# Rewriting the mixture-of-experts part behind an attention layer: first layer norm moved forward, routing by two values, experts between the fallback chunks

### Which function is being tuned?

```python
x = layernorm(x + attention(x, w_qkv, w_out))
probs = softmax(xf @ Wr); scores, experts = top_k(probs, 2); scores /= scores.sum(-1)
y_fb = gelu(xf @ fw1 + fb1) @ fw2 + fb2
for e in range(8):
    assign = experts == e
    eligible = assign.any(-1) & ~fb_mask
    rank = cumsum(eligible) - 1
    keep = eligible & (rank < CAP);  overflow = eligible & ~keep
    fb_mask |= overflow;  y = where(overflow, y_fb, y)
    idx = nonzero(keep, size=CAP)
    y_e = gelu(xf[idx] @ W1[e] + b1[e]) @ W2[e] + b2[e]
    y = y.at[idx].add(y_e * w_e[idx] * valid)
x = layernorm(x + y)
```

### Which lines change?

- Attention: LN1 of sequences 0 to 14 is done there. POOL takes the variance to the power of -0.5; DVE normalises in the last sequence's steps. The last sequence is handed over as `attn_last` and finished in the feed-forward block.
- Routing: the top-2 choice runs by groups of four chunks; two PSUM banks take turns for the ranks, and the strict upper triangle makes the ranks; only two values are inverted, in bf16, with no product on POOL.
- The weights of all experts stand in 8 extra columns of `z`, whose rows (136 values) go to HBM after the routing and are gathered with the weights.
- 6 fallback chunks run before the experts and 10 behind them. Their bias and mask move to DVE.
- LN2 goes chunk by chunk, its root again by POOL's power; all output is stored by rows of 512 B.

```diff
+        def root(b):                                   # attention, POOL
...
+            nc.gpsimd.tensor_tensor(rstd[:, ts], moments[:, ts, 1], minus_half[:, :], ALU.pow).then_inc(rstd_done, 1)
...
+                if b == BATCH - 1 and u >= DRAIN:      # attention, DVE
+                    first_norm(u - DRAIN)
...
-NV = 6
-EARLY = 12
+NV = 2
+ROW = E + EXP
+EARLY = 6
...
+        sp.wait_ge(w_ready, 1)
+        for k in range(CHUNKS):
+            sp.dma_start(x1_view[:, tiles_of(k), :], z[:, tiles_of(k), :]).then_inc(x1_out, 16)
...
-            nc.gpsimd.tensor_tensor(hot[:, :, :, 3:NV], hot[:, :, :, 0:1].to_broadcast([P, ONE_HOT, SLOT_TILES, PARTS]),
-                                    learn[c][:, t0:t0 + ONE_HOT, 2:].unsqueeze(2).to_broadcast([P, ONE_HOT, SLOT_TILES, PARTS]),
-                                    ALU.mult).then_inc(hot_w_done, 1)
...
+        def root(k):                                   # feed-forward, POOL
+            ts = tiles_of(k)
+            pool.wait_ge(aggr2_done, k + 1)
+            nc.gpsimd.tensor_scalar(veps[:, ts], moments[:, ts, 1], EPS, None, ALU.add).then_inc(veps_done, 1)
+            pool.wait_ge(veps_done, k + 1)
+            nc.gpsimd.tensor_tensor(rstd[:, ts], veps[:, ts], minus_half[:, :], ALU.pow).then_inc(rstd2_done, 1)
...
+        for k in range(CHUNKS):                        # PE
+            chunk_T(k)
+            g = (k - WAYS) // WAYS
+            if g >= 0 and k % WAYS == 0:
+                router(g)
+            if g >= 0 and k % WAYS == 2:
+                back(g)
...
+        for e in range(EXP):                           # DVE
+            step(vec.tensor_tensor(elig[e % 2][:, :], assign[:, :, e], free[:, :], ALU.mult))
+            vec.tensor_tensor_scan(before[e % 2][:, :], elig[e % 2][:, :], zeros[:, :], 0.0, ALU.add, ALU.add
+                                   ).then_inc(elig_done, 1)
+            if e > 0:
+                slots_of(e - 1)
...
             dve.wait_ge(rank_wr, e + 1)
+            step(vec.scalar_tensor_tensor(over_e[:, :], rank_bank(e), float(CAP), elig[e % 2][:, :], ALU.is_gt, ALU.mult))
+            step(vec.tensor_tensor(free[:, :], free[:, :], over_e[:, :], ALU.subtract))
...
+            vec.tensor_tensor(is_hi[n % 2][:, :, :], hi, slot_hi[:, :].unsqueeze(1).to_broadcast([P, ONE_HOT, SLOT_TILES]),
                               ALU.is_equal).then_inc(hi_done, 1)
             vec.tensor_tensor(one_lo[n % 2], lo, slot_lo[:, :].unsqueeze(1).to_broadcast([P, ONE_HOT, P]), ALU.is_equal)
             dve.wait_ge(hi_done, n + 1)
-            vec.tensor_tensor(hot[:, :, :, 1:3], hot[:, :, :, 0:1].to_broadcast([P, ONE_HOT, SLOT_TILES, 2]),
-                              learn[c][:, ts, 0:2].unsqueeze(2).to_broadcast([P, ONE_HOT, SLOT_TILES, 2]),
-                              ALU.mult).then_inc(hot_done, 1)
+            vec.tensor_tensor(one_hi[n % 2][:, :, :, :], is_hi[n % 2][:, :, :].unsqueeze(2).to_broadcast([P, ONE_HOT, NV, SLOT_TILES]),
+                              token_b[:, ts, :].unsqueeze(3).to_broadcast([P, ONE_HOT, NV, SLOT_TILES]), ALU.mult
+                              ).then_inc(hot_done, 1)
+            if n == 0:
+                step(vec.tensor_tensor(dense[:, :, :], dense[:, :, :], zc[:, :, :], ALU.add))
+                vec.tensor_tensor(z[:, :, E:ROW], dense[:, :, :], each(free[:, :]), ALU.mult).then_inc(w_ready, 1)
...
+        def late_y(k):
+
+            dve.wait_ge(y_rd, k + 1)
+            yb = y_fb[:, tiles_of(k), :]
+            step(vec.tensor_tensor(yb, yb, fb2[:, :].unsqueeze(1).to_broadcast([P, ST, E]), ALU.add))
+            step(vec.tensor_tensor(yb, yb, over[:, tiles_of(k)].unsqueeze(2).to_broadcast([P, ST, E]), ALU.mult))
...
+        for k in range(EARLY, EARLY + WAITING):
+            late_y(k)
+        for k in range(CHUNKS):
+            if k >= EARLY + WAITING:
+                late_y(k)
+            if k >= EARLY:
+                add_late(k)
+            statistics(k)
+            if k > 0:
+                scale_and_shift(k - 1)
+        scale_and_shift(CHUNKS - 1)
```

More of the change, by code:

```diff
@@ L739, in _ @@
         normalise(BATCH - 1, 1, NG - 1, spare_bank)
[L741 to L751, removed]
+        first_norm(BATCH - 2)
 TILES = BATCH * S // P
@@ L816, in feed_forward @@
     y_fb = sb("y_fb", [P, TILES, E])
-    gathered = sb("gathered", [P, SLOT_TILES, E])
-    gatheredT = sb("gatheredT", [P, SLOT_TILES, P])
+    gathered = sb("gathered", [P, SLOT_TILES, ROW])
+    gatheredT = sb("gatheredT", [P, 2, ET, P])
     logits = sb("logits", [P, TILES, EXP])
-    r8 = [sb(f"r8_{i}", [P, TILES, EXP]) for i in range(4)]
-    zc, oh1, oh2, slot_of = r8
+    r8 = [sb(f"r8_{i}", [P, TILES, EXP]) for i in range(6)]
+    zc, oh1, oh2, slot_of, assign, dense = r8
     cand = logits
-    m1, e2, sum8, den, free, elig, before, keep = (sb(f"r1_{i}", [P, TILES]) for i in range(8))
@@ L824, in feed_forward @@
[L824 to L829, removed]
+    m1, e2, sum8, den, free, keep, over_e, zeros, over, free_new = (sb(f"r1_{i}", [P, TILES]) for i in range(10))
+    elig = [sb(f"elig{i}", [P, TILES], BF16) for i in range(2)]
+    before = [sb(f"before{i}", [P, TILES], BF16) for i in range(2)]
@@ L837, in feed_forward @@
[L837 to L843, removed]
+    is_hi = [sb(f"is_hi{i}", [P, ONE_HOT, SLOT_TILES], BF16) for i in range(2)]
+    one_hi = [sb(f"one_hi{i}", [P, ONE_HOT, NV, SLOT_TILES], BF16) for i in range(2)]
@@ L1019, in _ @@
                 gather(e + AHEAD)
-        for n, (first, end) in enumerate(NORMS):
-            for k in LATE_AT.get(n, ()):
-                add_fb2(k)
-            pool.wait_ge(shift2_done, n + 1)
-            for k in range(first, end):
-                for tile in range(k * ST + NORM_TILES, (k + 1) * ST):
-                    last = nc.gpsimd.tensor_scalar(result[:, tile, :], sums[:, tile, :], rstd[:, tile:tile + 1],
-                                                   shift2[:, tile:tile + 1], ALU.mult, ALU.add)
-                last.then_inc(out_ready2, 1)
+        def root(k):
[4 more added lines that the diff above has]
+            nc.gpsimd.tensor_tensor(rstd[:, ts], veps[:, ts], minus_half[:, :], ALU.pow).then_inc(rstd2_done, 1)
@@ new lines, in normalise @@
+        def normalise(k):
+            pool.wait_ge(shift2_done, k + 1)
+            for tile in range(k * ST + NORM_TILES, (k + 1) * ST):
+                last = nc.gpsimd.tensor_scalar(result[:, tile, :], z[:, tile, 0:E], rstd[:, tile:tile + 1],
+                                               shift2[:, tile:tile + 1], ALU.mult, ALU.add)
+            last.then_inc(out_ready2, 1)
+        for k in range(CHUNKS):
+            root(k)
+            if k > 0:
+                normalise(k - 1)
+        normalise(CHUNKS - 1)
@@ L1032, in _ @@
     @block.tensor
     def _(pe):
-        def ranks(e):
-            pe.wait_ge(elig_done, e + 1)
-            nc.tensor.matmul(rank_ps[:, 0:TILES], upto[:, :], elig_b[:, :], start=True, stop=False)
-            nc.tensor.matmul(rank_ps[:, 0:TILES], ones[:, :], before_b[:, :], start=False, stop=True).then_inc(rank_wr, 1)
-        def hots(n):
-            pe.wait_ge(hot_done, n + 1)
-            pe.wait_ge(hot_w_done, n + 1)
-            for j in range(ONE_HOT):
-                mm = nc.tensor.matmul(hot_ps, one_lo[n % 2][:, j, :], one_hi[n % 2][:, j, :, :].rearrange("p t v -> p (t v)"),
-                                      start=(n == 0 and j == 0), stop=(n == NHOT - 1 and j == ONE_HOT - 1))
-            mm.then_inc(hot_used, 1)
@@ L1097, in back @@
             mm.then_inc(lg_wr, 1)
-        pieces = [(layer1, 0), (layer1, 1), (layer2, 0), (layer1, 2)]
-        for g in range(GROUPS):
-            k = g * WAYS
-            product, chunk = pieces[g]
-            for j in range(WAYS):
-                chunk_T(k + j)
-                if product is layer2 and j == 0:
-                    pe.wait_ge(ld_fb, N_FB)
-                if product is layer1 and j == 0:
-                    pe.wait_ge(tr_rd, chunk + 1)
-                product(chunk, [j])
-                if j == 1 and g > 0:
-                    back(g - 1)
-            router(g)
@@ L1114, in _, with ranks @@
-        for half in (0, 1):
-            layer2(1, HALVES[half])
-            if half == 0:
-                back(GROUPS - 1)
-        pe.wait_ge(consts, 1)
-        for k in range(2, EARLY):
-            for half in range(4):
-                step = 4 * k + half
-                if half >= 2:
-                    layer2(k, HALVES[half - 2])
+        def ranks(e):
+            pe.wait_ge(elig_done, e + 1)
+            nc.tensor.matmul(rank_bank(e), upto_less[:, :], elig[e % 2][:, :], start=True, stop=False)
+            nc.tensor.matmul(rank_bank(e), ones[:, :], before[e % 2][:, :], start=False, stop=True).then_inc(rank_wr, 1)
@@ new lines, in hots, with layer1 @@
+        def hots(n):
+            pe.wait_ge(hot_done, n + 1)
+            for j in range(ONE_HOT):
```

(188 more changed lines are left out.)

370 lines of the change are left out of this document (164 added, 206 removed).

### What does the profiler show before the change?

One profiled execution on the slowest core, in us unless ns is written; L12 is line 12 of the kernel. 1 busy time (PEld: TensorE's weight loads), 2 busy tenths in 40 slices (PEclk: granted clock), 3 DMA queues, 4 the chain that ended last, 5 costly groups with the idle time before them and its releaser, 6 DMA issues. The chain is left out here.

```text
span 1114.8 us, 19633 instructions
## 1 busy us (share of the span) xinstructions
PE 1009.0 (91%) x7032; PEld 392.7 (35%) x7032; DVE 868.9 (78%) x1855; ACT 741.3 (66%) x1415; POOL 297.7 (27%) x281
## 2 busy tenths in 40 slices
PE   4799999999999999999999999999996986679870
PEld 1123333233333323233333333333223664468660
DVE  3798898989889898988989898898915489973126
ACT  2057888788788887878887787887785542124335
POOL 4102213030321303032130303110001115768655
PEclk9999999999999999999999999999998999899895
DMA  4814352533435253443535344251003900033246
GB/s 128 223 49 140 85 150 74 128 117 76 139 77 152 75 132 102 92 139 70 153 76 138 106 87 139 62 148 28 11 2 95 291 1 1 1 107 61 26 111 207
DMA packets 100141, 111.41 MB, mean 100 GB/s; under 512 B 14160, under 2 KB 84048, under 8 KB 100048
## 3 DMA queue, kind: packets, MB, share of 16 engines
q1 hardware_dynamic: 95056, 103.37, 34.7%
q0 software_dynamic: 4992, 6.82, 3.2%
HBM read 57.53 MB, written 51.84 MB: 98 GB/s over the span
## 5 line engine op out<-in xcount | busy, mean ns | idle before, releaser
L637 DVE TENSOR_REDUCE neg_max<-max_ps 128x1 f32<-128x512 f32 x1024 | 656.8, 679 | 103.0 <-PE max_ps L395 100.5
L521 ACT ACTIVATE probs<-ring_ps 128x512 f32<-128x512 f32 x1024 | 545.6, 600 | 140.1 <-PE ring_ps L413 139.9
L395 PE MATMUL max_ps<-k_main,q_main 64*128 64x512 bf16 x1024 | 387.7, 393 | 13.3 <-DMA k_tail<-qk_rows 6.8
L413 PE MATMUL ring_ps<-q_tail,k_tail 64*128 64x512 bf16 x1024 | 316.2, 378 | 0.7 <-DMA q_tail<-max_part 0.7
L403 PE MATMUL ring_ps<-q_main,k_main 64*128 64x512 bf16 x1024 | 311.7, 382 | 1.5 <-ACT probs L521 0.6
L424 PE MATMUL pv_ps<-probs,v_ones 128*32 128x512 f32 x2048 | 272.7, 605 | 0.8 <-ACT probs L521 0.8
L403 PEld LDWEIGHTS ring_ps<-q_main,k_main 64*128 64x128 bf16 x1024 | 67.1, 94 | 274.0 <-ACT probs L521 231.3
L289 POOL CAST part<-whole 128x512 bf16<-128x512 f32 x28 | 17.0, 608 | 548.9 <-ACT whole L537 548.9
L395 PEld LDWEIGHTS max_ps<-k_main,q_main 64*128 64x128 bf16 x1024 | 95.8, 94 | 125.5 <-DVE neg_max L637 71.1
L413 PEld LDWEIGHTS ring_ps<-q_tail,k_tail 64*128 64x128 bf16 x1024 | 95.4, 95 | 10.8 <-DMA q_tail<-max_part 1.2
L1208 ACT ACTIVATE hidden<-h_ps,fb_sb 128x512 f32<-128x512 f32 x64 | 43.7, 688 | 46.3 <-PE h_ps L1054 46.2
(11 more groups left out here) (168 smaller groups left out, 910.5 us busy)
## 6 DMA issues: line engine op xcount, KB each, us to landing
qk_rows<-part SPq DMA_DIRECT2D x96, 384.0 KB, 3.9
q_main<-qk_rows SPq DMA_DIRECT2D x64, 256.0 KB
k_main<-qk_rows SPq DMA_DIRECT2D x64, 256.0 KB
x_stage<-in_L_attn_x POOLq DMA_DIRECT2D x16, 256.0 KB, 4.4
z<-in_L_attn_x SPq DMA_DIRECT2D x16, 256.0 KB, 5.2
x_rows<-z SPq DMA_DIRECT2D x16, 256.0 KB, 2.6
sum_rows<-z SPq DMA_DIRECT2D x16, 256.0 KB, 2.9
z<-sum_rows SPq DMA_DIRECT2D x16, 256.0 KB, 5.5
```

Source lines behind the costliest of these rows:

```text
L395: nc.tensor.matmul(max_ps[:, n % BANKS, :], q_main[c][rows, pair, t * P:(t + 1) * P], k_main[c][rows, pair, :], start=True, stop=True).the ...
L413: nc.tensor.matmul(exp_bank(n), k_tail[c][rows_of(j % 2), 2 * g + j // 2, t * P:(t + 1) * P], q_tail[c][rows_of(j % 2), 2 * g + j // 2, :] ...
L521: nc.scalar.activation(probs[u % 2][:, j, :], exp_bank(n), ACT.Exp, scale=SCALE).then_inc(exp_done, 1)
L637: nc.vector.tensor_reduce(neg_max[pair // HP][:, parity_of(slot), pair % HP, t:t + 1], max_ps[:, n % BANKS, :], AX.X, ALU.max, negate=True ...
```

### How fast was the old version?

| | us |
|---|---|
| median of 3 runs | 1117.4 (1114.75 to 1117.55) |
| time of the profiled execution | 1116.6 |
| its span in the trace | 1114.8 |
| last attention output copied (ACT L564 ends) | 846.35 |
| first transpose of the feed-forward block (PE L1079) | 850.83 |
| PE, DVE, ACT, POOL busy, whole span | 1009.0, 868.9, 741.3, 297.7 |
| PE, DVE, POOL busy in 930 to 950 | 11.76, 20.00, 13.25 |
| PE, DVE, POOL busy in 1090 to 1115 | 0.00, 15.02, 16.26 |

### What was expected?

The prediction took the kernel's feed-forward part as phases one after another on different engines: 31 (front) + 28 (one-hots) + 4 (gathers) - 15 (tail) = 48 us less, so 1069 us, range 1048 to 1087.

### What happened to the run time?

The edit saved 3.3% of the run time.

The kernel takes 1079.2 us (median of 4 runs, 1077.44 to 1080.43) against 1116.72 us before in the same comparison. The ratio is 0.9665 with an interval of 0.9646 to 0.9685: 37.5 us less. The prediction was 1069 us, with a range of 1048 to 1087. The profiled execution has a span of 1076.9 us, 37.9 us less than before.

What follows compares the result with a forecast made beforehand.

Steps and rivals of the forecast that it cites:

- The front, up to the first one-hot: Feed-forward start, first copy to first one-hot, 73.5 us before: about 31 us saved.
- The shorter end of attention: End of attention, ahead of the feed-forward block's first copy: 3 us saved, counted in the front.
- The transposes without LN1 and without three fallback chunks: Front, until the top-2 choice: copies and last hop take some 17 us, where 33 stood.
- Three quarters of the top-2 choice beside the copies: Front: twelve top-2 steps of 0.70 us move under the copies, 5 us saved.
- The ranks and what stands behind them: Front, after top-2: alternating banks and fewer DVE steps save perhaps 5 us, two shorter step lists 2 us.
- A one-hot round: One-hot phase: 3.8 us a round with contiguous bf16 tiles; eight rounds and the row numbers take 35 us, 28 saved.
- the gathers follow the row numbers at once: One-hots to first gather: no wait counted after the row numbers; 62.7 us becomes 35 us, 28 saved.
- The gathers: Gather phase, 26.6 us before: three bias adds, about 4 us, go.
- The scatters: Scatter phase up to the tail: its 63.8 us stay as they are.
- ten late chunks fit beneath the scatters: Scatter phase: ten late fallback chunks fit beneath its 63.8 us.
- The tail: Kernel end, 36 us before: VectorE's added adds, biases and masks at about 0.70 us an operation cost 15 us more.
- The feared way to be slower: Tail: GpSimd's power takes some 6 us per four columns, about 60 us more, giving 1130 us; slower 0.04.

### Why was the prediction nearly right, and where it was 10 us short?

**The main cause of the 37.5 us** is that the first gather starts 52.8 us earlier in the trace: 30.7 us are won up to the first one-hot, 22.1 us from there to the first gather. Two runs bear on this. Taking GpSimd's product of three weight parts out of the old kernel's one-hot rounds, with the tiles and VectorE's instructions as they were, brought it from 1117.7 to 1100.0 us, 17.7 us less. Putting LN1 of fifteen sequences back into the new kernel's feed-forward block brought it from 1079.2 to 1094.8 us, 15.6 us more. The second figure holds only once three fallback chunks are out of the front as well: in the old kernel LN1 ran beside TensorE's transposes and those chunks, and VectorE sat idle for 15.8 us behind it, so moving LN1 alone could hardly have paid there. At the other end the tail, from the first load of the summed rows to the last store, gave 17.2 us back.

**The front, up to the first one-hot, was said to save 31 us and saved 30.7 us, and nearly so part by part.** The shorter end of attention was priced at 3 us and gave 5.1 us (first copy at 846.88 instead of 851.98 us). The transposes without LN1 and without three fallback chunks were priced at 16 us and gave 15.1 us: ScalarE copied the last logits 16.8 us after its first copy, against 17 us predicted, and the last group of top-2 steps began 1.3 us later, because VectorE was still at the third. Three quarters of the top-2 choice beside the copies were priced at 5 us and gave 4.5 us. The ranks and what stands behind them were priced at 7 us and gave 6.0 us, with a gap of 4.1 us left in which VectorE waited for ScalarE's exponentials. So the reasoning held, but by little: in this front ScalarE's copies and VectorE's steps end within 1.3 us of each other, and the prediction had priced only the copies. With LN1 put back VectorE was busy 23.27 of the first 24 us of the block, and the kernel took 15.6 us longer. The removed fallback chunks were not put back in any run.

**A one-hot round, priced at 3.8 us, took 3.54 us.** The ground given for it was right too: VectorE's 768-element product took 3.27 us because GpSimd multiplied beside it. Without GpSimd's product the same instruction on the same tile took 1.58 us, and 1.08 us in the new kernel, whose tiles are contiguous. The Trainium skill says so too ("GPSIMD Engine Reference", section 1, Specifications): the two engines share their SBUF interfaces, and a VectorE instruction with two SBUF inputs contends with GpSimd. The traces agree, by 3270 against 1581 ns for VectorE and by 17.67 us against twice 1.27 us for GpSimd's bias adds.

**The step that failed first was that the gathers follow the row numbers at once.** The prediction took 28 us off between the first one-hot and the first gather; 22.1 us came. The row numbers were ready after 34.0 us, against 35 us predicted, and then the gathers waited 6.5 us for the sixth fallback chunk's bias add in GpSimd's queue. The prediction had charged that queue for the adds between the gathers and gave no time to those ahead of them, although the sixth chunk's second layer was placed so that TensorE ended it after the last one-hot round. Row numbers and first gather fell together in the old kernel, so the old rows did not show it. With that add moved behind the second expert's gathers, these started 7.1 us earlier but the scatters only 2.5 us: a gather slowed from 0.98 to 4.32 us beside VectorE's adds took 3.3 us, and the moved add 1.3 us.

**The gathers (4 us saved) were right.** The scatters, said to stay, took 1.8 us longer until the first load. With three of four products of the late chunks' second layer left out on TensorE this went away (62.9 us, as before the change), so by these traces it is a price of the ten late chunks; by what way was not followed.

**The tail, said to cost 15 us more by VectorE's passes, cost 17.2 us more, and for another reason.** With VectorE nearly the only limit, that is with GpSimd's half of the last step and three quarters of the late second layers left out, the tail takes 45.6 us, 8.5 us longer than the old one of 37.1 us. The 15 us were the 22 new passes at 0.70 us, with nothing taken off for the four chunks' adds of the old tail (1.1 to 1.3 us each, about 5 us). What the prediction left out is that GpSimd's roots and tiles now stand between VectorE's chunks. In the first ten of 16 chunks VectorE waited eight times for GpSimd's root, since a chunk keeps GpSimd busy for 2.2 to 2.7 us (a root of 1.04 us, a small add, two tiles) and VectorE for less; behind the last one it waited 2.0 us, 7.4 us in all. In the last six, where VectorE adds, biases and masks, both are full: a chunk takes 3.59 us, against 3.42 us without GpSimd's tiles, and beside VectorE's work GpSimd's two tiles stretch from 0.88 to 1.85 us and its small add from 0.23 to 0.65 us. The mis-sized term is therefore the added cost of the tail: 15 us forecast on VectorE, measured 17.2 us, of which 8.5 us are VectorE's and 8.7 us came off with GpSimd's half and three quarters of the late second layers left out, 2.5 us with the first alone and none with the second alone. That the term came within 2.2 us is in part luck: VectorE's share was set too high and GpSimd's waits were left out.

**That ten late chunks fit beneath the scatters was wrong.** A chunk takes TensorE 7.0 us, so ten take 70 us, and they begin only when the experts are through there; the last one's copy came at 1062.1 us, 39.5 us after the first load had been issued. The new kernel's chain of waits runs through them: from 978 to 1023.5 us it stands on TensorE's experts and the first four late chunks, whose last result VectorE finishes before the first statistics (chain of waits, kernel after):

```profile
1019.90 3.58 PE rank_ps L1093 x32
...
1023.51 0.59 ACT y_fb L1206
1024.20 0.70 DVE y_fb L1420
```

There they are nearly level with the loads, which were issued at 1022.63 us: with three of four late second-layer products left out, the tail was as long as before, 54.3 us, and only the stretch of the scatters shrank by 1.9 us. But in the tail they stood 2.5 us behind GpSimd, and with GpSimd's half left out alone they became the limit.

**The feared way to be slower did not come.** GpSimd's power on four columns takes 1.04 us and not 6 us. It still is the longest single instruction that a chunk puts on that engine.

Of the missing 10 us, 6 are the gathers' wait, 2 the tail and 2 the scatters.

### What carries over to other kernels?

When a phase gets shorter, look at everything that stands in the queue of the engine which starts the next one: work that used to be done in time can now be what it waits for. Price a helper's small instruction together with what the other engine does beside it: GpSimd and VectorE stretched each other's instructions here from a fifth (0.68 to 0.82 us) to thirteenfold (1.27 to 16.4 us). A load taken off an engine is worth only what the next engine leaves: LN1 lay beneath TensorE's work while the fallback chunks stood beside it and was worth 15.6 us without them, and in the tail of 54.3 us one cut left 51.8 us and two left 45.6 us.

### What did the runs show of the hardware?

- VectorE and GpSimd slow each other in both ways. GpSimd's two bias adds, 1.27 us each when alone, did not end before VectorE's one-hot rounds did, 17.67 us later, while the rounds themselves kept 3.54 us. Beside GpSimd's product over 1152 elements (4.18 us), on the other hand, VectorE's 768 elements took 3.53 us instead of 1.45 us in seven of eight rounds, and ended 1.3 us after GpSimd's, about the time that it takes alone, as if it had waited for the other's end. In the eighth round it was the other way round: VectorE's took 1.44 us and GpSimd's 5.45 us. What decides between the two was not tried.
- A gather's issue took 4.32 us instead of 0.98 us while VectorE did 20 scaled adds of 128 by 128; the one just ahead of it, beside the same adds, took 1.18 us, as a first gather did without them (1.17 us).
- The one-hot comparison of 2048 elements gained hardly anything from bf16 operands in place of f32: 2.28 against 2.40 us. The Trainium skill ("VectorE: DVE Perf Modes", The perf-mode tier table) gives 1224 ns for such a bf16 instruction; the measurement doesn't reach that. The same page of the Trainium skill, under Mode 2×_1P, wants unit steps, and one operand here repeats one value along its innermost axis, which fits the measured time but was not tried.
- GpSimd's power of 128 by 4 values took 1.02 to 1.06 us nearly everywhere, and at most 1.45 us beside VectorE's adds.
